# Softmax kept in PSUM, a new order of steps 1, 5 and 6, and another order of the last tiles' ffn in a gated attention block

**Trace summary.** How to read it: one execution, slowest core, us unless ns; L and a number is a source line. 1 busy time by engine, 2 the same in 40 slices (tenths; PEclk the granted TensorE clock), 3 DMA queues, 4 the chain that set the end, 5 groups by cost and what they waited for, 6 DMA issues and landing times.

```text
span 167.1 us, 2731 instructions; the slowest of 8 cores (165.1 to 167.1 us)
## 1 busy us (share of the span) xinstructions
PE 155.7 (93%) x1041; PEld 138.3 (83%) x1041; DVE 129.8 (78%) x175; ACT 94.4 (57%) x141; POOL 92.3 (55%) x60
## 2 busy tenths in 40 slices
PE   6398999999999799999999999999989999999990
PEld 6288998999689698997998989889869978668870
DVE  1776699979999999998999479649787833975374
ACT  3086797677787639188548374862971546462020
POOL 1700185839949996359109780997599398300000
PEclk9999999999999999999999999999999999999999
DMA  5899914996307029954395707025600000000003
GB/s 130 202 255 398 338 47 153 300 331 216 137 0 251 0 73 377 263 175 118 143 275 224 251 0 251 0 35 220 249 2 4 0 0 2 0 6 0 0 0 126
DMA packets 5293, 23.18 MB, mean 139 GB/s; under 512 B 864, under 2 KB 1376, under 8 KB 3232
## 3 DMA queue, kind: packets, MB, share of 16 engines
q1 hardware_dynamic: 5040, 22.74, 41.6%
q0 software_dynamic: 96, 0.26, 0.5%
q10 hardware_dynamic: 144, 0.00, 0.0%
HBM read 22.48 MB, written 0.52 MB: 138 GB/s over the span
## 4 chain that ended last, share of the span: by engine, by line
PE 68%; DVE 16%; ACT 4%; issue 4%; POOL 4%; DMA 2%; DVEq 0%; SPq 0%; POOLq 0%; ACTq 0%
PE bank L545 18%; PE bank L547 17%; PE bank L546 17%; PE bank L622 8%; DVE probs L888 4%; PE bank L650 3%; DMA x_sb<-in_x 2%; PE bank L551 2%; POOL q_rot L341 2%; ACT q_swap L381 2%; PE bank L632 2%; DVE probs L880 2%; DVE soft L886 2%; POOL q_swap L329 2%; DVE probs L896 1%
## 5 line engine op out<-in xcount | busy, mean ns | idle before, releaser
L545 PE MATMUL bank<-xt_hi,wq_lo 128*128 128x256 f32 x128 | 36.7, 287 | 0.0
L329 POOL TENSOR_TENSOR q_swap<-q_swap,sin_q_t 128x512 f32<-128x512 f32 x16 | 24.0, 1502 | 22.8 <-ACT q_swap L381 22.8
L546 PE MATMUL bank<-xt_lo,wq_hi 128*128 128x256 f32 x128 | 36.0, 281 | 0.0
L547 PE MATMUL bank<-xt_hi,wq_hi 128*128 128x256 f32 x128 | 36.0, 281 | 0.0
L341 POOL TENSOR_TENSOR q_rot<-q_cos,q_swap 128x512 f32<-128x512 f32 x16 | 28.9, 1808 | 3.1 <-DVE q_cos L872 1.8
L545 PE MATMUL bank<-wo_hi,o_lo 128*128 128x512 f32 x64 | 26.5, 413 | 0.9 <-DVE o_lo L901 0.9
L839 DVE TENSOR_TENSOR wq_lo<-stage,wq_hi 128x1024 fp32r<-128x1024 f32 x16 | 25.0, 1570 | 1.5 <-ACT wq_hi L381 1.5
L547 PE MATMUL bank<-wo_hi,o_hi 128*128 128x512 f32 x64 | 25.3, 396 | 0.0
L546 PE MATMUL bank<-wo_lo,o_hi 128*128 128x512 f32 x64 | 25.3, 395 | 0.0
L545 PEld LDWEIGHTS bank<-xt_hi,wq_lo 128*128 128x128 f32 x128 | 24.1, 188 | 0.0
L546 PEld LDWEIGHTS bank<-xt_lo,wq_hi 128*128 128x128 f32 x128 | 24.1, 188 | 0.0
(11 more groups left out here) (126 smaller groups left out, 313.9 us busy)
## 6 DMA issues: line engine op xcount, KB each, us to landing
stage<-in_wo SPq DMA_DIRECT2D x8, 1024.0 KB, 5.9
stage<-in_wq SPq DMA_DIRECT2D x7, 1024.0 KB, 7.2
stage<-in_wk SPq DMA_DIRECT2D x3, 512.0 KB, 7.3
stage<-in_wq SPq DMA_DIRECT2D x2, 512.0 KB, 10.6
stage<-in_wv SPq DMA_DIRECT2D x2, 512.0 KB, 11.9
stage<-in_wv SPq DMA_DIRECT2D x1, 1024.0 KB, 6.4
x_sb<-in_x SPq DMA_DIRECT2D x2, 256.0 KB, 3.5
ctx_sb<-in_ctx SPq DMA_DIRECT2D x2, 256.0 KB, 5.8
```

Of the source, the lines that this page charges most:

```text
L329: nc.gpsimd.tensor_tensor(sw, sw, across(sin_q_t, 2), ALU.mult).then_inc(q_sin_ok, 1)
L545: nc.tensor.matmul(to, a_lo, b_hi, start=start, stop=False)
L546: nc.tensor.matmul(to, a_hi, b_lo, start=False, stop=False)
L547: return nc.tensor.matmul(to, a_hi, b_hi, start=False, stop=stop)
```

**Old kernel.**

| | us |
|---|---|
| time, three runs: median (lowest to highest) | 181.89 (168.79 to 182.43) |
| the profiled execution: its own time | 168.87 |
| its span, slowest core (all cores) | 167.1 (165.1 to 167.1) |
| busy TensorE matmul / VectorE / ScalarE / GpSimd | 155.7 / 129.8 / 94.4 / 92.3 |
| granted TensorE clock of that core | 0.999 |

**Reference program.**

```python
# x (32, 64, 512), ctx (32, 64, 512), 32 heads of 128, 8 key/value heads, all f32
q, k, v = layernorm(x) @ Wq, ctx @ Wk, ctx @ Wv     # split into heads
q, k = q*cos + rotate_half(q)*sin, k*cos + rotate_half(k)*sin
scores = where(mask == 0, -1e9, q @ k.T / sqrt(128))   # 4 query heads share a key head
x = x + tanh(g_xattn) * (softmax(scores) @ v -> heads joined) @ Wo       # Wo (4096, 512)
w = broadcast_to(kernel[None, :], (8, 512*512//8)).reshape(512, 512)     # ternary; 64 rows, repeated 8 times
x = x + tanh(g_ffn) * (layernorm(x) @ w)
```

**Change tried.** The softmax (mask, maxima, subtraction, exponential, sums) works in place in the bank of the scores, and only the final scaling writes `probs`; its wait for the last turn moves there. In step 1 both low parts of o come before the scaling, and `cap` is made a few operations earlier. TensorE adds one result head more before `attend` in step 5, and one fewer in step 7. GpSimd makes the low parts of the output weights of groups 0, 4 and 5, and no longer of 6, which falls to VectorE. In the tail, tile 0's rows are folded by a VectorE reduction, turned once on 64 rows ahead of the last result head of tile 1, and its ffn passes run on 64 rows. The ffn's gate is worked into its weights and the factor 2 into `centre`. The inverse root is 2 / (v / s + s), with s the root of v that ScalarE gives, without the multiplications of before. ScalarE scales tile 0's ffn, GpSimd adds it, and its second half is stored from ScalarE's queue.

```diff
--- before.py
+++ after.py
@@ -55,7 +55,7 @@
 
 FFN_STEP = KV - 4
 
-POOL_RESULTS = (0, *range(KV - 4, KV - 1))
+POOL_RESULTS = (0, KV - 4, KV - 3)
 
 
 def need(eng, what, count):
...
@@ -128,6 +129,7 @@
         centre = sb("centre", [P, P], F32R)
         ffn_hi, ffn_lo = (wk_hi[:, h].rearrange("p c n -> p (c n)") for h in range(KU))
 
+        ffn_part = q_cos[:, 0, :]
         fold_hi, fold_lo = (xt_hi[:, n, :].rearrange("p (t n) -> p t n", t=TILES) for n in range(2))
 
         bank = [ctx.enter_context(nc.psum_tensor(f"bank{i}", [P, 512], F32)) for i in range(8)]
...
@@ -227,7 +231,7 @@
 
         def by_row():
 
-            return probs[:, :].rearrange("p (n k) -> p n k", k=SEQ)
+            return st_b[:, :].rearrange("p (n k) -> p n k", k=SEQ)
 
         def of_rows(n):
 
@@ -275,13 +279,18 @@
             for n in range(SLOTS, len(LOADS)):
                 load(n)
 
-            for n, (t, cols) in enumerate([(0, slice(0, E)), (1, slice(0, E // 2)), (1, slice(E // 2, E))]):
-                sp.wait_ge(f_out, n + 1)
-                sp.dma_start(out_v[:, t, cols], x_sb[:, t, cols]).then_inc(stored, 16)
-            sp.wait_ge(stored, 16 * (n + 1))
+            halves = (slice(0, E // 2), slice(E // 2, E))
+            sp.wait_ge(first_out, 1)
+            sp.dma_start(out_v[:, 0, halves[0]], x_sb[:, 0, halves[0]]).then_inc(stored, 16)
+            sp.wait_ge(f_out, 1)
+            sp.dma_start(out_v[:, 1, halves[0]], x_sb[:, 1, halves[0]]).then_inc(stored, 16)
+            sp.wait_ge(f_out, 2)
+            sp.dma_start(out_v[:, 1, halves[1]], x_sb[:, 1, halves[1]]).then_inc(stored, 16)
+            sp.wait_ge(stored, 16 * 4)
 
         @block.gpsimd
         def _(pool):
+            nc.gpsimd.memset(eps[:, :], EPS).then_inc(eps_ok, 1)
             nc.gpsimd.memset(warm[:, :], 0.0).then_inc(warm_ok, 1)
             nc.gpsimd.memset(ident[:, :], 0.0).then_inc(ident_ok, 1)
             pool.wait_ge(ident_ok, 1)
...
@@ -373,6 +383,10 @@
                 if g in POOL_RESULTS:
                     low_results(g)
 
+            for n, cols in enumerate((slice(0, E // 2), slice(E // 2, E))):
+                pool.wait_ge(part_ok, n + 1)
+                nc.gpsimd.tensor_tensor(x_sb[:, 0, cols], x_sb[:, 0, cols], ffn_part[:, cols], ALU.add).then_inc(first_out, 1)
+
         @block.scalar
         def _(act):
             act.dma_start(pos_i[:, :], pos).then_inc(pos_in, 16)
@@ -429,7 +443,7 @@
 
             def exponentials(g):
                 act.wait_ge(sub_ok, g + 1)
-                nc.scalar.activation(probs[:, :], probs[:, :], ACT.Exp, scale=SCALE).then_inc(exp_ok, 1)
+                nc.scalar.activation(st_b[:, :], st_b[:, :], ACT.Exp, scale=SCALE).then_inc(exp_ok, 1)
 
             def empty_turned(g):
                 act.wait_ge(turn_done, g + 1)
@@ -519,7 +533,7 @@
                     copy(ffn_f, ffn_i[:, :].bitcast(I8)).then_inc(ffn_f_ok, 1)
                 if g == FFN_STEP + 1:
                     act.wait_ge(ffn_done, 1)
-                    copy(ffn_hi, kv_b[:, :]).then_inc(ffn_hi_ok, 1)
+                    nc.scalar.activation(ffn_hi, kv_b[:, :], ACT.Copy, scale=gates[:, 3:4]).then_inc(ffn_hi_ok, 1)
                 high("O", g, 0)
                 if g in LATER:
                     high_keys(LATER[g][1])
@@ -530,12 +544,27 @@
 
             def high_fold(t):
                 act.wait_ge(f_turned, t + 1)
-                copy(fold_hi[:, t, :], fold_b[t][:, 0:P]).then_inc(f_hi, 1)
-
-            roots(0, 1, 2)
-            for t in range(TILES):
-                high_fold(t)
-            roots(1, TILES, 3)
+                rows_of = slice(0, P if t else FOLD)
+                copy(fold_hi[rows_of, t, :], fold_b[t][rows_of, 0:P]).then_inc(f_hi, 1)
+
+            def last_root(t):
+                act.wait_ge(f_var, t + 1)
+                nc.scalar.activation(norm[:, 1, t:t + 1], mean_var[:, t, 1:2], ACT.Sqrt, bias=eps[:, :]).then_inc(f_root, 1)
+
+            def first_part(cols):
+                nc.scalar.activation(ffn_part[:, cols], q_b[0][:, cols], ACT.Copy, scale=norm[:, 2, 0:1]).then_inc(part_ok, 1)
+
+            act.wait_ge(eps_ok, 1)
+            high_fold(0)
+            last_root(0)
+            act.wait_ge(inv_ok, 1)
+            act.wait_ge(f_done, 1)
+            first_part(slice(0, E // 2))
+            high_fold(1)
+            last_root(1)
+            first_part(slice(E // 2, E))
+            act.wait_ge(first_out, 2)
+            act.dma_start(out_v[:, 0, E // 2:], x_sb[:, 0, E // 2:]).then_inc(stored, 16)
 
         @block.tensor
         def _(pe):
@@ -734,42 +763,50 @@
             pe.wait_ge(k_cos_ok, KV // KU)
             nc.tensor.matmul(kv_b[:, :], centre[:, :], ffn_f, start=True, stop=True).then_inc(ffn_done, 1)
             result(g - 2, 1, range(2, GROUP))
-            result(g - 1, 0, range(0, 3))
+            result(g - 1, 0)
             attend(g)
             scores(g + 1)
             g = KV - 2
             project_q(g + 1, 0)
             project_q(g + 1, 1)
             turn_probs(g)
-            result(g - 2, 0, range(3, GROUP))
             result(g - 2, 1)
+            result(g - 1, 0, range(0, 1))
             attend(g)
             scores(g + 1)
             g = KV - 1
-            result(g - 2, 0)
+            result(g - 2, 0, range(1, GROUP))
             result(g - 2, 1)
             turn_probs(g)
             result(g - 1, 0)
             attend(g)
             result(g - 1, 1)
-            for t in range(TILES):
-                result(g, t)
-
-
-            for t in range(TILES):
-                pe.wait_ge(f_x, t + 1)
-                for c in range(C):
-                    ins = nc.tensor.matmul(fold_b[t][:, 0:P], x_sb[:, t, c * P:(c + 1) * P], ident[:, :],
-                                           start=c == 0, stop=c == C - 1)
-                ins.then_inc(f_turned, 1)
-            for t in range(TILES):
+            result(g, 0)
+            result(g, 1, range(0, 3))
+
+            pe.wait_ge(f_sum, 1)
+            pe.transpose(fold_b[0][0:FOLD, 0:P], block_sum[:, :], ident[:, :]).then_inc(f_turned, 1)
+            result(g, 1, range(3, GROUP))
+
+            def last_product(t):
+                rows_of = slice(0, P if t else FOLD)
                 pe.wait_ge(f_hi, t + 1)
 
                 pe.wait_ge(ffn_lo_ok, 1)
-                nc.tensor.matmul(q_b[t][:, :], fold_hi[:, t, :], ffn_lo, start=True, stop=False)
-                nc.tensor.matmul(q_b[t][:, :], fold_hi[:, t, :], ffn_hi, start=False, stop=False)
+                nc.tensor.matmul(q_b[t][:, :], fold_hi[rows_of, t, :], ffn_lo[rows_of, :], start=True, stop=False)
+                nc.tensor.matmul(q_b[t][:, :], fold_hi[rows_of, t, :], ffn_hi[rows_of, :], start=False, stop=False)
                 pe.wait_ge(f_lo, t + 1)
-                nc.tensor.matmul(q_b[t][:, :], fold_lo[:, t, :], ffn_hi, start=False, stop=True).then_inc(f_done, 1)
+                nc.tensor.matmul(q_b[t][:, :], fold_lo[rows_of, t, :], ffn_hi[rows_of, :], start=False,
+                                 stop=True).then_inc(f_done, 1)
+
+            last_product(0)
+            for c in range(C):
+
+                pe.wait_ge(f_x, 2 + c // 2)
+                ins = nc.tensor.matmul(fold_b[1][:, 0:P], x_sb[:, 1, c * P:(c + 1) * P], ident[:, :],
+                                       start=c == 0, stop=c == C - 1)
+            ins.then_inc(f_turned, 1)
+            last_product(1)
 
         @block.vector
         def _(dve):
...
+            def row_stats(t, adds):
+                dve.wait_ge(f_x, adds)
+                nc.vector.bn_stats(stats[:, t, :], x_sb[:, t, :]).then_inc(f_stats, 1)
+
+            def row_variance(t):
+                dve.wait_ge(f_stats, t + 1)
+                nc.vector.bn_aggr(mean_var[:, t, :], stats[:, t, :]).then_inc(f_var, 1)
+
+            def variance_sum(t):
+                dve.wait_ge(f_var, t + 1)
+                nc.vector.tensor_scalar(norm[:, 0, t:t + 1], mean_var[:, t, 1:2], EPS, None, ALU.add).then_inc(var_sum, 1)
+
+            def over_root(t):
+                dve.wait_ge(f_root, t + 1)
+                nc.vector.reciprocal(norm[:, 3, t:t + 1], norm[:, 1, t:t + 1]).then_inc(over_ok, 1)
+
+            def root_total(t):
+
+                dve.wait_ge(var_sum, t + 1)
+                dve.wait_ge(over_ok, t + 1)
+                nc.vector.scalar_tensor_tensor(norm[:, 4, t:t + 1], norm[:, 0, t:t + 1], norm[:, 3, t:t + 1],
+                                               norm[:, 1, t:t + 1], ALU.mult, ALU.add).then_inc(total_ok, 1)
+
+            def inverse(t):
+                dve.wait_ge(total_ok, t + 1)
+                nc.vector.reciprocal(norm[:, 2, t:t + 1], norm[:, 4, t:t + 1]).then_inc(inv_ok, 1)
+
+            def sum_blocks():
+
+                dve.wait_ge(f_x, 1)
+                nc.vector.tensor_reduce(block_sum[:, :], x_sb[:, 0, :].rearrange("p (c n) -> p n c", n=FOLD), X,
+                                        ALU.add).then_inc(f_sum, 1)
 
```

(89 more changed lines are left out.)

**Predicted.** The prediction took TensorE to bound the kernel, with only its idle gaps and the tail to win. It summed 168.8 - 1.4 (gaps) - 0.7 (tail) = 166.7 us, and predicted 166.6 us, range 164.6 to 168.6.

**After the run.** New time over old: 0.972, so faster.

| | before | after |
|---|---|---|
| time, six runs each: median (lowest to highest), us | 181.75 (168.39 to 182.43) | 172.66 (163.61 to 181.35) |
| ratio of the runs compared, 95% interval | | 0.972 (0.967 to 0.977) |
| span of the profiled execution: slowest core (all cores), us | 167.1 (165.1 to 167.1) | 162.0 (161.0 to 162.0) |
| busy matmul / VectorE / ScalarE / GpSimd, us | 155.7 / 129.8 / 94.4 / 92.3 | 153.2 / 122.3 / 94.7 / 85.0 |

The medians mix in executions in which some cores were held at a lower clock (about 0.83), whatever the kernel; the ratio leaves those out, and compares 168.39 and 168.79 us with 163.61, 163.77 and 164.20 us. That is about 4.8 us, faster by 2.8%, where 2.2 us had been forecast.

The account below looks back on a forecast made before the run.

Parts of the forecast that it names:

- TensorE bounds the kernel, so only its idle time can be won: Whole kernel from 20 us on: TensorE idles only in short gaps, and the change can win only that idle time.
- The gaps are 2.0 us, and 1.4 of them come back: TensorE's gaps in step 1, between steps 5 and 6, and in step 7: 1.4 us expected back of 2.0 us.
- The subtraction takes 1.35 us in SBUF and 0.69 us with a source in PSUM: VectorE's softmax: PSUM shortens the 1.35 us subtraction, as masking takes 0.69 us; about 0.7 us or more a step.
- The moved head covers the wait for the rotated queries: Step 5: one result head (three matmuls of 512 columns) moved from step 7 covers TensorE's wait for the rotated queries.
- Tail: 0.7 us less: Tail, 5.1 us from tile 1's add to the last add's end: 0.7 us less, despite tile 0's block sums.
- The way to the other side: Group 6's low parts delay step 7's masking and tile 0's store ends last: each over 1 us, giving 169.5 us.

**Why the prediction was wrong.**

The main cause of the outcome: in the kernel before, VectorE's subtraction and final scaling have both sources in SBUF, and whenever one of them begins under a running GpSimd instruction it ends 0.55 us after that instruction, in place of 0.69 us after its own start. With the softmax in PSUM this does not happen. With that part alone the kernel before took 164.69 us (one run) in place of about 168.6, 3.9 of the 4.8 us that the whole change brought; with the softmax alone put back into SBUF, the changed kernel took 167.36 us (one run) in place of 163.8.

"Steps" below are the eight steps of the kernel, 0 to 7, one for each key/value head, timed from the start of one group of score matmuls to the next and given as medians over the cores.

- **"TensorE bounds the kernel, so only its idle time can be won": right in kind.** With the softmax in PSUM, TensorE shows no idle time from step 0 to the last attend, and steps 2, 3 and 4, which had none before, did not get shorter (steps 3 and 4 together 30.58 us before, 30.69 after). The prediction's reason for them, that result matmuls fill the wait, was not tested: in these steps GpSimd was idle at the subtraction, which took 0.69 us before as well.
- **"The gaps are 2.0 us, and 1.4 of them come back": the step that failed.** In the changed kernel this term measured 4.0 us: 0.6 us in step 0, 1.2 in step 1 and 2.1 in steps 5 to 7. The softmax in PSUM alone gave 0.6, 1.3 and 2.3 us there, 4.2 us. The gaps had been read off TensorE's busy time: 0.9 us in step 1, 0.7 us between steps 5 and 6, 0.45 us in step 7, nothing in step 0. By cores, the idle time that the profile shows in these steps is 2.4 us (median). The rest of the waits hides in the records: a matmul is drawn longer than the time after which the next one could start, as result matmuls of 0.40 us follow each other every 0.23 us. A short wait then shows as no idle time at all, and a longer one as too little. After the turn of step 7's probabilities on core 2, for instance, the next matmul came 0.61 us after the turn's start in the kernel before, just after VectorE's low part of o (end at 144.84 us, matmul at 144.90), and 0.35 us after it with the softmax in PSUM, where that low part was ready before the turn. No idle time is shown for either.
- **"The subtraction takes 1.35 us in SBUF and 0.69 us with a source in PSUM": the right operation, the wrong reading.** The mean hid two kinds: 0.69 us with GpSimd idle (steps 2 to 4), and 1.6 to 2.2 us in steps 1, 5, 6 and 7, just where TensorE had to wait. So what was taken off the path there was not 0.65 but 0.9 to 1.5 us a step, and in steps 0 and 1 up to 0.6 us more from the scaling. In steps 5 to 7 the subtraction ended 0.55 us after GpSimd's instruction each time. With GpSimd idle in step 7 it took 0.69 us in SBUF too; with its first source alone moved to PSUM it took 0.69 us under a running GpSimd. The Trainium skill (SBUF — State Buffer, "Who interferes with whom" and "Summary: rules for kernel authors") says that a VectorE instruction with two SBUF inputs contends with a GpSimd instruction that reads SBUF, and that the second to issue blocks until the first is done. The 0.55 us agree with that, as most of the operation's 0.69 us runs after GpSimd's end, and so do the mask and the maxima, which have at most one input in SBUF and stayed at 0.69 us.
- **"The moved head covers the wait for the rotated queries": right without the softmax in PSUM, not needed with it.** With the orders and GpSimd's lighter share alone, steps 5 to 7 gave 1.5 us: the head moved from step 7 into step 5 filled the wait there (0.7 us), and GpSimd, idle in step 7, left the subtraction at 0.69 us (0.8 us). With these parts put back in the changed kernel, steps 5 to 7 took 36.24 us against 36.27 us, and the time was 164.3 us (median of three) against 163.8, with intervals that overlap. The two parts cure the same waits.
- **"Tail: 0.7 us less": right in sum.** From the last attend to the end it went from 17.21 to 16.50 us, with the new tail alone to 16.52 us. In parts: from tile 1's gated add to the end of the last add it is 4.12 in place of 5.10 us, but that add starts 0.4 us later after the last attend (10.01 in place of 9.64 us), where the block sums of tile 0 had been given 0.2 us.
- **The way to the other side did not come.** It had VectorE's new low parts of the output weights of group 6 delay step 7's mask, and tile 0's store end last. The mask started 2.04 us after the first score matmul of step 7 in both kernels, though VectorE came straight from those low parts. The store of tile 0's second half was issued 0.6 us ahead of tile 1's.

The sum of the prediction gives 166.7 us and its last line has 166.6; nothing hangs on that. A part of the 4.8 us belongs to the slowest core. In the kernel before step 0 took from 11.70 to 12.78 us, differing by core; with the softmax in PSUM it was 11.7 to 11.8 us in all.

**What to carry to other kernels.**

Look at the shortest and the longest of an operation's instances before using its mean: if they differ by a factor of three, lay the other engines' timeline beside the long ones. A VectorE operation on a tile that comes from PSUM anyway can stay there, so that it does not have two sources in SBUF while GpSimd works. And measure what a step costs from start to start of the same instruction, against a step that has no wait; idle time of TensorE in the profile gave here only about half of what could be won (2.0 us on the slowest core, 2.4 us as the median of the cores, of 4.2).

**What the runs showed of the hardware.**

- VectorE, 128x512 f32 with both sources in SBUF: 0.69 us with GpSimd idle, up to 2.24 us when it begins under a GpSimd operation of 2.4 us; its end lies 0.55 us after that of the GpSimd operation it met (54 cases in the kernel before). The second source counts even where it is only 8 values a partition, repeated over 64 columns (`soft`): with the large source alone moved to PSUM the stretch is gone.
- It goes the other way too, and the change leaves most of it there. In the changed kernel (core 2) VectorE makes low parts of weights, both sources in SBUF, from 118.55 to 119.77 us; GpSimd's rotation that starts at 118.77 us takes 2.16 us, where the same operation takes 1.29 us when it meets no such instruction. It ends 1.16 us after VectorE's. Over all cores of that kernel 72 of GpSimd's 128 last rotation steps began under such a VectorE instruction and ended 1.14 to 1.17 us after it; the other 56 took 1.28 to 1.30 us.
- The same operation with its first source in PSUM took 0.70 us (into PSUM) and 0.69 us (into SBUF), under GpSimd or not. Whether both sources in SBUF and the output in PSUM would be stretched was not tried.
- The exponential took 582 ns from PSUM to PSUM and 634 ns in SBUF.
